# First attention layer: a tile's wide edge attributes summed by PE, slot by slot, in place of VectorE reductions

## The diff under test

The sum over slots moves into `edges` on PE. For each slot, the masked attributes (128 nodes x 128 features) are the stationary operand and the identity is the moving one, so that each product is the slot's attributes turned, and all of a tile's products are accumulated in one PSUM region. ScalarE copies that region as it copied the transpose before. `gather_sum` on VectorE, the two buffers `agg` and `agg_part`, PE's transpose and its semaphore are gone. The attributes' buffer is now released by PE (`s_agg`), not by VectorE.

```diff
@@ -610,7 +610,7 @@
     s_msk, s_agg = B.sem("attributes_masked"), B.sem("attributes_summed")
     s_v, s_z, s_e, s_m = B.sem("vector_chain"), B.sem("logits_ready"), B.sem("weights_made"), B.sem("rows_weighted")
     s_acc, s_o, s_sq, s_st = B.sem("weighted_summed"), B.sem("output_ready"), B.sem("squared"), B.sem("sums_taken")
-    s_at, s_ac, s_am, s_ae = B.sem("agg_transposed"), B.sem("agg_copied"), B.sem("edge_projected"), B.sem("edge_kept")
+    s_ac, s_am, s_ae = B.sem("agg_copied"), B.sem("edge_projected"), B.sem("edge_kept")
     s_sh = B.sem("shift_summed")
     with ExitStack() as ph:
         node = B.sb("node_columns", [P, TILES, 4], F32, ph)
@@ -632,8 +632,6 @@
         meta = B.sb("meta", [P, 2, UMAX, 32], F32, ph)
         attr = K.X[:, :, :].rearrange("p t w -> p (t w)")
         G = B.sb("rows", [P, ROOM, D + 4], F32, ph)
-        agg = B.sb("agg", [P, 2, D], F32, ph)
-        part = B.sb("agg_part", [P, D], F32, ph)
         aggT = B.sb("aggT", [P, 2, P], F32, ph)
         z = B.sb("logits", [P, 2, max(SLOTS) + 1, 4], F32, ph)
         mx = B.sb("maxima", [P, 4], F32, ph)
@@ -764,22 +762,6 @@
                     if k:
                         select(units[k - 1])
                 select(units[-1])
-
-            def gather_sum(t):
-
-                for j, i in enumerate(TILE_PARTS[t]):
-                    n = PARTS[i][2]
-                    ve.wait_ge(s_msk, i + 1)
-                    if j == 0 and t >= 2:
-                        ve.wait_ge(s_at, t - 1)
-                    to = part[:, :] if j else agg[:, t % 2, :]
-                    m = nc.vector.tensor_reduce(to, attr[:, pat[i] * D:(pat[i] + n) * D].rearrange("p (s d) -> p d s", d=D),
-                                                AX.X, ALU.add)
-                    if j:
-                        link(m)
-                        m = nc.vector.tensor_tensor(agg[:, t % 2, :], agg[:, t % 2, :], part[:, :], ALU.add)
-                    m.then_inc(s_agg, 1)
-                    ve.wait_ge(s_agg, i + 1)
 
             def soften(t):
 
@@ -851,7 +833,6 @@
                 if t < TILES:
                     places(t)
                 if 1 <= t <= TILES:
-                    gather_sum(t - 1)
                     soften(t - 1)
                     edges(t - 1)
                 if t >= 2:
@@ -896,7 +877,7 @@
                     m.then_inc(s_msk, 1)
 
             def edges(t):
-                ac.wait_ge(s_at, t + 1)
+                ac.wait_ge(s_agg, TILE_PARTS[t][-1] + 1)
                 nc.scalar.copy(aggT[:, t % 2, :], pa[:, 0:P]).then_inc(s_ac, 1)
 
             def soften(t):
@@ -956,10 +937,17 @@
                     m.then_inc(s_lk, 1)
 
             def edges(t):
-                pe.wait_ge(s_agg, TILE_PARTS[t][-1] + 1)
+
                 if t:
                     pe.wait_ge(s_ae, t)
-                nc.tensor.transpose(pa[:, 0:P], agg[:, t % 2, :], K.ident[:, :]).then_inc(s_at, 1)
+                for j, i in enumerate(TILE_PARTS[t]):
+                    n = PARTS[i][2]
+                    pe.wait_ge(s_msk, i + 1)
+                    for k in range(n):
+                        m = nc.tensor.matmul(pa[:, 0:P], attr[:, (pat[i] + k) * D:(pat[i] + k + 1) * D], K.ident[:, :],
+                                             start=j == k == 0, stop=i == TILE_PARTS[t][-1] and k == n - 1,
+                                             skip_group_check=True)
+                    m.then_inc(s_agg, 1)
                 pe.wait_ge(s_ac, t + 1)
                 nc.tensor.matmul(pa[:, P:2 * P], aggT[:, t % 2, :], K.wew[:, :], start=True, stop=True,
                                  skip_group_check=True).then_inc(s_am, 1)
```

## What the kernel has to compute

```python
edge_emb = edge_attr @ We + be                                    # edge_attr_128: 50000 x 128
edge_agg = jax.ops.segment_sum(edge_emb, dst, num_segments=num_nodes)
x_comb = jnp.concatenate([x, edge_agg], axis=-1)
neigh = jax.ops.segment_sum(x_comb[src], dst, num_segments=num_nodes)
h = x_comb + neigh
return jax.nn.relu(h @ W1 + b1) @ W2 + b2
```

## The kernel as it stood

| of the profiled execution | |
|---|---|
| its own time | 3884.82 us |
| span in the trace | 3880.4 us |
| mean granted PE clock | 0.687 of full speed |
| busy: PE / VectorE / ScalarE / GpSimd | 1796.0 / 2145.7 / 613.4 / 2590.6 us |
| 350 to 450 us, inside the first layer: PE / VectorE / ScalarE / GpSimd | 45.75 / 69.77 / 25.39 / 75.63 us of 100 |
| PE clock in that stretch | 0.63 |
| VectorE reductions of wide attributes, 250 to 1150 us | 64.8 us (first parts, x24) and 30.6 us (later parts, x23) |

### Profiler output for the unedited kernel

One profiled execution on the slowest core, in us unless ns is written; L12 is line 12 of the kernel. 1 busy time (PEld: TensorE's weight loads), 2 busy tenths in 40 slices (PEclk: granted clock), 3 DMA queues, 4 the chain that ended last, 5 costly groups with the idle time before them and its releaser, 6 DMA issues. The chain is left out here.

```text
span 3880.4 us, 23897 instructions
## 1 busy us (share of the span) xinstructions
PE 1796.0 (46%) x6337; PEld 1025.0 (26%) x6338; DVE 2145.7 (55%) x4405; ACT 613.4 (16%) x1634; POOL 2590.6 (67%) x2732
## 2 busy tenths in 40 slices
PE   0234441444211011677676776776343345544553
PEld 0222221222100000443454453454222223221221
DVE  5657663666432233686687676887664678111111
ACT  0122221222100000222233232222000001000000
POOL 0267755775477777677775777774777674777776
PEclk9856655666555555787888888787666666676776
DMA  2133324333122322122321222321334332122321
GB/s 53 53 93 85 96 68 71 88 89 82 45 56 55 55 55 54 49 56 55 51 56 42 54 60 56 56 60 49 106 104 102 92 108 71 51 53 52 53 53 44
DMA packets 139461, 255.13 MB, mean 66 GB/s; under 512 B 51672, under 2 KB 83907, under 8 KB 139322
## 3 DMA queue, kind: packets, MB, share of 16 engines
q0 software_dynamic: 98960, 233.47, 25.3%
q1 hardware_dynamic: 40362, 20.09, 2.0%
HBM read 236.81 MB, written 16.55 MB: 65 GB/s over the span
## 5 line engine op out<-in xcount | busy, mean ns | idle before, releaser
L1284 POOL DMA_INDIRECT rows<-convolution_rows,sources x850 | 816.4, 960 | 310.2 <-issue 257.5
L154 POOL DMA_INDIRECT rows<-second_rows,sources x425 | 401.4, 945 | 205.4 <-issue 129.2
L154 POOL DMA_INDIRECT rows<-attention_rows,sources x425 | 402.9, 948 | 185.0 <-issue 128.6
L706 POOL DMA_INDIRECT rows<-first_rows,source_rows x425 | 402.0, 946 | 182.0 <-issue 128.0
L154 POOL DMA_INDIRECT rows<-last_rows,sources x425 | 401.3, 944 | 170.6 <-issue 129.2
L1784 DVE TENSOR_TENSOR rows<-rows,edge_weights 128x1024 f32<-128x1024 f32 (+6 forms) x65 | 66.7, 1026 | 443.9 <-DMA rows<-last_rows,sources 443.9
L1310 PE MATMUL node<-one_over_count,messages 128*128 128x128 f32 x1700 | 272.9, 337 | 55.7 <-ACT messages L1368 55.7
L1297 PE MATMUL message<-conv_edge_w,meta_T 128*128 128x512 f32 (+3 forms) x468 | 257.6, 636 | 85.7 <-DVE messages L1437 79.0
L1144 DVE TENSOR_REDUCE acc<-rows 128x128 f32<-128x1792 f32 (+15 forms) x25 | 94.8, 3792 | 360.3 <-DMA rows<-second_rows,sources 360.3
L1310 PEld LDWEIGHTS node<-one_over_count,messages 128*128 128x128 f32 x1700 | 268.8, 252 | 78.0 <-ACT messages L1368 73.3
L1755 PE MATMUL edge_weights<-L_edge_w,meta_T 128*128 128x512 f32 (+3 forms) x234 | 160.0, 822 | 243.2 <-DVE rows L1784 240.2
(11 more groups left out here) (382 smaller groups left out, 3688.9 us busy)
## 6 DMA issues: line engine op xcount, KB each, us to landing
rows<-convolution_rows,sources POOLq DMA_INDIRECT x850, 2.5
rows<-first_rows,source_rows POOLq DMA_INDIRECT x425, 2.6
rows<-second_rows,sources POOLq DMA_INDIRECT x425, 2.5
rows<-attention_rows,sources POOLq DMA_INDIRECT x425, 2.8
rows<-last_rows,sources POOLq DMA_INDIRECT x425, 2.5
convolution_rows<-new_rows SPq DMA_DIRECT2D x50, 64.0 KB, 1.6
attention_rows<-new_rows SPq DMA_DIRECT2D x25, 128.0 KB
own_projection<-x_by_degree SPq DMA_DIRECT2D x1, 1700.0 KB, 9.3
```

Of the source, the lines that this page charges most:

```text
L154: nc.gpsimd.indirect_dma_start(out=G[:, at[t] + f - OFF[t], 0:width], out_offset=None, in_=table, in_offset=bass.IndirectOffsetOnAxis(ap=K ...
L706: nc.gpsimd.indirect_dma_start(out=G[:, at[t] + f - OFF[t], :], out_offset=None, in_=K.t0, in_offset=bass.IndirectOffsetOnAxis(ap=raw[:, f ...
L1284: nc.gpsimd.indirect_dma_start(out=G[:, uat[u] + k, :], out_offset=None, in_=K.tb[i], in_offset=bass.IndirectOffsetOnAxis(ap=K.idx[:, f0 + ...
```

## Timing with the edit

The edit hardly moved the run time (-0.32%).

| | before | after |
|---|---|---|
| time, median of seven runs | 3888.09 us | 3874.83 us |
| profiled execution: its own time / its span | 3884.82 / 3880.4 us | 3874.83 / 3869.7 us |
| ratio after to before, 95% interval | | 0.9968 (0.9956 to 0.9979) |
| mean granted PE clock, whole span | 0.687 | 0.702 |
| 160 to 960 us: PE / VectorE busy | 307.80 / 480.13 us | 426.74 / 381.87 us |

The kernel is 13.3 us faster by the medians (0.32%). In the profiled executions the pass is 13.1 us shorter (201.59 to 961.52 before, 202.77 to 949.56 after). What comes ahead of it and what comes behind it are each 1.2 us longer (2918.9 us behind it before, 2920.1 us after), so the span is 10.7 us shorter. That the pass alone comes so near to the 13.3 us is in part chance: parts that no edit touches differ by a microsecond or more between two executions.

The account below looks back on a forecast made before the run. GpSimd's row-gather issue was taken to set the pace. About 4 us at the first long wait plus 2.5 us at the end gave 6.5 us off 3888.2, so 3881.7 us, expected between 3876.5 and 3887.5.

Parts of the forecast that it names:

- GpSimd sets the pace: Row gathers issue one behind another; removing VectorE's reductions shortens the stage only at the first long wait and its end.
- The first wait: GpSimd's first long wait, at the 41-slot tile: it resumes about 4 us earlier than at 558.37.
- Within tile 11: PE's weighted sums ahead of GpSimd's first resume start 2 us earlier and take about 6 us, not nearly 8.
- A slot had been priced: PE's cost per slot: about 0.58 us at the low clock or 0.33 us at the high one.
- The second wait: GpSimd's second long wait, at the 41-slot tile: no gain, since the 41 rows land last, after the attributes.
- The end: Stage's end: weighted sums start near 948.2, not 949.87, and warm save 1 us more; 2.5 us in all.
- The way to slower: PE stays at low clock: 24 slots take 14 us, GpSimd resumes some 2 us later, 3891 us; slower given 0.05.

Follow-up runs that it names:

- the kernel with first slots only: The full change, but PE sums only the first slot of each part of up to 12 slots; 3877.89 us, ratio 0.9969 to the kernel before.

## Looking back

### Why the prediction was right in its places and wrong in its size

The kernel got 13.3 us faster (3888.09 to 3874.83 us), where 6.5 us were forecast. The main cause: GpSimd, which issues the gathers that pace the first layer, waits for free places in the ring of gathered rows before the 41-slot tile 12, until PE has made the weighted sums of the 24-slot tile 11, and this wait fell from 27.95 to 15.83 us. It fell because VectorE no longer reduces the wide attributes of the two tiles ahead, 10 and 11: with those two alone taken over by PE and 23 tiles left as they were, the wait was 15.35 us and the time 11.7 us below the kernel before. PE's higher clock is the smaller part: with the reductions gone and nearly no products on PE in their place the wait was 18.11 us, so 9.8 of the 12.1 us come from VectorE's time alone, at the pass's old clock of 0.62, and 2.3 with the faster sums. The split is a rough one, for it depends on which is taken first (a busier PE with all reductions kept gave 3.4 us), and single executions differ by some 1 us.

- GpSimd sets the pace, and the reductions count only at its first long wait and at the end of the pass. Right: the two long waits and the end make up 12.5 of the 13.1 us by which the attention pass became shorter, and two tiles of 25 gave nearly all. Elsewhere VectorE's free time turned into waits for rows that had yet to land: 187.4 us in 24 waits over the pass, 11.1 us in two before.
- The first wait would shrink by 4 us. Wrong, and this is the step that failed: it shrank by 12.1. The forecast took away the reductions of tile 11 and left the moment at which VectorE comes to them where it was, near 536. That moment itself moved. VectorE's and PE's queues are in order: tile 10's reductions, its weighted sums, the look-ups for tile 12, then tile 11's softmax. Whatever tile 10 saves arrives at tile 11, through VectorE and through ScalarE's masks, which stand behind the same look-ups. With tile 11 alone on PE the wait fell by 6.6 us (about 5.4 of it the edit's); tile 10 brought 6.0 more. The sign that it would was in the trace of before: VectorE took tile 10's rows at 500.04 without a wait for them, and ran behind. The chain stops there, because after the change tile 10's softmax waits 7.95 us for its rows to land; it begins 37.4 us ahead of GpSimd's last issue before the wait with all tiles on PE and 37.3 with the two, for 30.4 before the change.
- Within tile 11, weighted sums 2 us earlier and 2 us shorter. With that tile alone changed they started 4.9 us earlier, 1.2 of it not the edit's, and ran until the resume in 6.30 in place of 7.93 us. The 24 products took 8.19 us where 9.5 were reckoned, and copy and projection 0.7 where 1.2 were. A slot had been priced at 0.33 us at the high clock and 0.58 at the low one, from a group of only four instructions at each; it cost 0.25 us at a granted clock of 1.00 and 0.46 to 0.50 at 0.50.
- The second wait would not change. It grew by 1.3 us: tile 12's rows landed 0.6 us later behind GpSimd's issues, and its weighted sums took 12.24 in place of 11.55 us, at a granted clock of 0.75 in place of 0.80.
- The end would give 2.5 us. It gave 1.7. The nine products took 4.18 us, at a granted clock of 0.50, where 3.0 were reckoned from the high clock: PE had stood still for 6 us ahead of them. With only one of them left the end was 2.0 us shorter still.
- The way to slower was a PE that stays at the low clock. It did not come about at tile 11, where 24 products in a row ran right up to the weighted sums, and those took 5.54 us for fourteen instructions at a granted clock of 1.00; behind 2.49 us of idling in the kernel with first slots only the same fourteen took 8.57 us at 0.65. Over the 800 us around the pass PE's busy time rose from 307.8 to 426.7 us and its granted clock from 0.62 to 0.69. The Trainium skill (TensorE: Matmul & The Clock Gate, Part 1) puts it that the throttled state, 1.2 of 2.4 GHz, is the default and that activity releases it. The trace agrees with that.
- The clock had a share beyond the one forecast in tile 11's own sums. With all reductions kept on VectorE and PE made busier by products of constants, the wait fell by 3.4 us although tile 11's own sums took longer (7.88 for 7.16 us): the weighted sums of the whole pass shrank from 157.6 to 140.0 us, and tile 10's softmax began 5.2 us further ahead of GpSimd's last issue before the wait. That the sums of earlier tiles, by ending sooner, let the look-ups behind them begin sooner fits this, but no run shows it tile by tile. The Trainium skill (PSUM — Partial Sum Buffer, Engine vs sequencer instructions) says that matmuls start and complete in program order. In these traces the look-ups of tile 12 start 0.28 us behind the end of tile 10's sums in every kernel.

Little else was bought. All of the reductions that the change took away had cost VectorE 97.7 us (67.1 and 30.6) and 83.4 us more of waiting for their masks; PE took on 167.3 us of products for them, and the time moved by 13.3.

### What to carry to other kernels

When an engine paces a stage and waits at one place, do not only take the work out of the last step before the wait. Follow the chain back through the in-order queues to the first step that waits for something from outside, here the rows' landing. In this kernel what was saved on the way from there arrived at the wait, and a step that takes its operands without waiting for them was the sign that the chain went on upstream. Two tiles moved to the less busy engine were worth nearly as much here as twenty-five.

### What the runs showed that was not expected

- Work of no use on PE went with a faster kernel: 850 product instructions whose result nobody reads, with nothing removed, brought the median from 3889.49 to 3882.78 us (0.9972 to 0.9992 by the interval). The granted clock of the pass was 0.71 in place of 0.62, and its weighted sums took 140.0 us in place of 157.6. How this becomes 6.7 us of the whole is not shown, for the profiled execution has only 1.9 us of it in the pass. Where PE had stood still for 3.62 us behind such products, the next weighted sums took 7.88 us; without a gap the same fourteen instructions took 5.54 us.
- A slot's product, two instructions on a stationary operand of its own, cost 0.39 us on average over the pass (167.3 us for 425 slots): 0.25 us at a granted clock of 1.00 (2.27 us for eighteen instructions at 491.30) and 0.46 to 0.50 us at 0.50 (4.18 us for eighteen at 934.17, 2.50 us for ten at 598.72).
